# A graph convolution and state-space layer: rotated order of column blocks, and a bias product in bf16

**Profile.** How to read it: one execution, slowest core, us unless ns; L and a number is a source line. 1 busy time by engine, 2 the same in 40 slices (tenths; PEclk the granted TensorE clock), 3 DMA queues, 4 the chain that set the end, 5 groups by cost and what they waited for, 6 DMA issues and landing times.

```text
span 3128.2 us, 40518 instructions
## 1 busy us (share of the span) xinstructions
PE 2950.8 (94%) x12544; PEld 1711.4 (55%) x12544; DVE 2741.5 (88%) x2216; ACT 2456.7 (79%) x2784; POOL 1289.4 (41%) x928
## 2 busy tenths in 40 slices
PE   4999999999999999999999999999999999999865
PEld 3655555555555555555655555555555555555422
DVE  7999999999999999996018999998999989999987
ACT  5899999999999999997457666776767677666642
POOL 2421212222222212222004566665666656566645
PEclk7999999999999999999999999999999999999987
DMA  7488778888787778775667777876777867777531
GB/s 229 155 253 238 241 231 259 246 246 244 239 248 238 239 235 260 237 246 181 192 216 278 292 277 259 313 273 247 289 268 282 291 255 285 266 276 286 207 115 64
DMA packets 315100, 758.29 MB, mean 242 GB/s; under 512 B 14825, under 2 KB 49138, under 8 KB 283250
## 3 DMA queue, kind: packets, MB, share of 16 engines
q1 hardware_dynamic: 314994, 757.20, 73.0%
HBM read 684.79 MB, written 72.35 MB: 242 GB/s over the span
## 4 chain that ended last, share of the span: by engine, by line
ACT 28%; PE 27%; issue 23%; DVE 15%; DMA 2%; POOL 2%; SPq 1%; DVEq 1%; ACTq 0%; POOLq 0%
PE ps_layer L1302 14%; ACT edge L390 9%; ACT edge L384 9%; DVE hs L1231 6%; PE ps_layer L1283 6%; ACT edge L371 5%; ACT edge L378 3%; DMA adj_slot<-in_adj_dram 2%; PE ps_layer L601 2%; DVE hc L1240 1%; DVE ps_layer L1216 1%; DVE conv L1172 1%; PE ps_layer L589 1%; PE ps_layer L1331 1%; POOL whole L957 1%
## 5 line engine op out<-in xcount | busy, mean ns | idle before, releaser
L601 PE MATMUL ps_layer<-edge,msg 128*128 128x512 f32 x2048 | 920.2, 592 | 1.4 <-DVE msg L447 1.4
L1302 PE MATMUL ps_layer<-whole,h 128*128 128x512 f32 x1568 | 740.9, 603 | 0.0
L946 POOL TENSOR_TENSOR y<-y,hc 128x1024 f32<-128x1024 f32 x224 | 528.8, 2361 | 508.9 <-DVE hc L1240 500.1
L1126 ACT ACTIVATE whole<-ps_layer 128x512 f32<-128x512 f32 x784 | 424.4, 594 | 327.4 <-PE ps_layer L1283 304.0
L484 DVE SCALAR_TENSOR_TENSOR edge<-edge 128x2048 f32<-128x2048 f32 x256 | 601.0, 2347 | 75.5 <-ACT edge L390 73.9
L1231 DVE TENSOR_TENSOR_SCAN hs<-da,state,ps_layer 128x512 f32<-128x512 f32 x512 | 626.3, 1264 | 23.9 <-ACT da L1110 8.8
L589 PEld LDWEIGHTS ps_layer<-ident,adj_slot 128*128 128x128 f32 x4096 | 459.7, 142 | 244.7 <-ACT edge L384 131.9
L589 PE MATMUL ps_layer<-ident,adj_slot 128*128 128x128 f32 x4096 | 518.0, 279 | 76.6 <-DVE adj_slot L454 46.7
L601 PEld LDWEIGHTS ps_layer<-edge,msg 128*128 128x128 f32 x2048 | 369.7, 190 | 372.2 <-issue 370.4
L371 ACT ACTIVATE edge<-edge 128x2048 f32<-128x2048 f32 x256 | 493.3, 1927 | 1.9 <-DVE edge L484 1.9
L1283 PEld LDWEIGHTS ps_layer<-ident,adj_slot 128*128 128x128 f32 x3136 | 368.1, 142 | 230.1 <-issue 193.9
(11 more groups left out here) (112 smaller groups left out, 2349.6 us busy)
## 6 DMA issues: line engine op xcount, KB each, us to landing
adj_slot<-in_adj_dram SPq DMA_DIRECT2D x452, 1024.0 KB, 7.6
bc_sb<-bc_rows SPq DMA_DIRECT2D x128, 1024.0 KB, 7.0
rows_turned<-stage SPq DMA_DIRECT2D x60, 1024.0 KB, 9.0
adj_slot<-rows_turned SPq DMA_DIRECT2D x60, 1024.0 KB, 4.9
x_both<-in_x_dram SPq DMA_DIRECT2D x16, 256.0 KB, 8.4
out_dram<-x_both SPq DMA_DIRECT2D x16, 256.0 KB, 2.5
og<-out_dram SPq DMA_DIRECT2D x16, 256.0 KB, 5.1
out_dram<-og SPq DMA_DIRECT2D x16, 256.0 KB, 10.4
```

Of the source, the lines that this page charges most:

```text
L601: ins = nc.tensor.matmul(acc, msg[:, j, :], edge[:, k % EDGES, b * GR:(b + 1) * GR], start=(j == 0), stop=(j == N // P - 1))
L946: nc.gpsimd.tensor_tensor(v, v, hc[:, k % 2], ALU.add).then_inc(y_added, 1)
L1126: nc.scalar.activation(whole[:, k % 2, b, :], bank(b % 2), ACT.Identity).then_inc(kept, 1)
L1302: ins = nc.tensor.matmul(acc, h2[:, j, :], rows, start=first, stop=last)
```

**Timings so far.**

- time, median of 3: 3132.63 us (3131.97 to 3135.61)
- profiled execution: 3130.01 us, span 3128.2 us
- mean granted TensorE clock: 0.974 of full speed
- busy PE, DVE, ACT, POOL: 94%, 88%, 79%, 41% of the span
- adj loads / kept blocks loaded in layer 2: 452 of 1 MB, 7.6 us to landing / 60 of 1 MB, 4.9 us
- chain that ended last: ACT 28%, PE 27%, issue 23%, DVE 15%

**Reference program.**

```python
h = relu(layernorm(x));  x = x + where(adj < 1, exp(-2 (1/adj - 1)**2), 0) @ (h @ W + B)   # layer 1
h = relu(layernorm(x));  x = x + L1(h, adj)                                                # layer 2
def L1(x, adj):
    h = relu(adj @ x @ gcn_w + gcn_b)
    h = (h - mean) * rsqrt(var + EPS) * ln_g + ln_b
    return mamba(h)          # in-projection, 4-tap conv, 16-state scan over rows, gate, out-projection
```

**Patch.** In groups 1 to 15 of layer 2, step k now takes column block (k + 2) mod 16, so the kept blocks are at steps 0, 4, 8 and 12 and lie in slot 0; group 0 keeps its order. The kept blocks themselves, and what layer 1 writes, stay the same. ScalarE no longer waits for the products of two steps back in a step that copies nothing. The bias `gcn_b` is split once, by VectorE, into three bf16 rows whose sum is the float32 bias (value, remainder, remainder of that); SyncE lays them on three partitions, and the product of `ones` with the bias is a three-row bf16 matmul. An increment of a semaphore that nobody awaits is added on SyncE once per group.

```diff
--- before.py
+++ after.py
@@ -51,30 +51,51 @@
 FINAL_AT = 3
 PARAMS = 14
 QUAD = 4
+PARTS = 3
 POOL_ITEM = 1
 RATES = 4
 BANK = 512
 LN_EXP = "natural_log_exp_and_others"
 KEEP = 4
 KEPT = 2
-RAWS = K // KEEP
+KEPT_STEPS = tuple(range(KEPT, K, KEEP))
+RAWS = len(KEPT_STEPS)
 
 
 def raw(g, k):
 
-    return k % KEEP == KEPT and not (isinstance(g, int) and g == 0)
+    return k in KEPT_STEPS and not (isinstance(g, int) and g == 0)
 
 
 def raw_no(g, k):
 
-    return RAWS * (g - 1) + (k + KEEP - 1 - KEPT) // KEEP
+    return RAWS * (g - 1) + sum(step < k for step in KEPT_STEPS)
 
 
 def plain_no(g, k):
 
     if isinstance(g, int) and g == 0:
         return k
-    return K + (K - RAWS) * (g - 1) + k - (k + KEEP - 1 - KEPT) // KEEP
+    return K + (K - RAWS) * (g - 1) + k - sum(step < k for step in KEPT_STEPS)
+
+
+def column(g, k):
+
+    return k if isinstance(g, int) and g == 0 else (k + KEPT) % K
+
+
+def plain2_no(g, k):
+
+    if isinstance(g, int) and g == 0:
+        return k
+    return K + (K - RAWS) * (g - 1) + sum(column(g, step) not in KEPT_STEPS for step in range(k))
+
+
+def raw_at(g, k):
+
+    if k < 0 and isinstance(g, int):
+        g -= 1
+    return raw(g, column(g, k % K))
 
 
 def after(eng, sem, count):
...
@@ -640,7 +661,9 @@
 
     gcn_w_sb = sb("gcn_w_sb", [D, D])
     gcn_b_row = sb("gcn_b_row", [1, D])
-    ones_row = sb("ones_row", [1, P])
+    gcn_b_parts = sb("gcn_b_parts", [1, PARTS, D], BF16)
+    gcn_b_rows = sb("gcn_b_rows", [PARTS, D], BF16)
+    ones_rows = sb("ones_rows", [PARTS, P], BF16)
     ln_g_sb = sb("ln_g_sb", [D, 1])
     ln_b_sb = sb("ln_b_sb", [D, 1])
     w_in_sb = sb("w_in_sb", [D, 2 * DI])
...
@@ -785,11 +811,15 @@
     a_exp = sem("a_exp")
     a_ready = sem("a_ready")
     adj_here = [sem(f"adj2_here{i}") for i in range(SLOTS)]
-    kept_rows = adj_slot[:, KEPT].rearrange("p r c -> p (r c)")
+    kept_rows = [adj_slot[:, slot].rearrange("p r c -> p (r c)") for slot in range(SLOTS)]
+    slot_free = sem("slot_free")
     turned = sem("turned2")
     kept = sem("kept2")
     mm_done = sem("mm2_done")
     at_ready = sem("at_ready")
+    b_part = sem("b_part")
+    b_less = sem("b_less")
+    b_rows = sem("b_rows")
     gcn_ps = sem("gcn_ps")
     gcn_relu = sem("gcn_relu")
     v_own = sem("v_own2")
@@ -886,17 +916,21 @@
             for k in range(K):
                 if product_in(g):
 
+                    c = column(g, k)
                     if isinstance(g, int) and K * g + k < SLOTS:
                         sp.wait_ge(done["turned"], 2 * (K * G + k - SLOTS + 1))
-                    elif raw(g, k):
+                    elif raw_at(g, k - SLOTS):
                         sp.wait_ge(mm_done, K * g + k - SLOTS + 1)
                     else:
-                        back = 3 if isinstance(g, int) and (g == 0 or g == 1 and k < KEPT) else 2
-                        sp.wait_ge(turned, JB * (plain_no(g, k) - back))
-                    if raw(g, k):
-                        sp.dma_start(kept_rows, rows_turned[g, k // KEEP]).then_inc(adj_here[k % SLOTS], 16)
+                        since = sum(not raw_at(g, step) for step in range(k - SLOTS + 1, k))
+                        sp.wait_ge(turned, JB * (plain2_no(g, k) - since))
+                    if not isinstance(g, int) and c == 0:
+                        sp.sem_inc(slot_free, 1)
+                    if raw(g, c):
+                        sp.dma_start(kept_rows[k % SLOTS], rows_turned[g, c // KEEP]
+                                     ).then_inc(adj_here[k % SLOTS], 16)
                     else:
-                        sp.dma_start(adj_slot[:, k % SLOTS], adj_v[g, :, :, k * CW:(k + 1) * CW]
+                        sp.dma_start(adj_slot[:, k % SLOTS], adj_v[g, :, :, c * CW:(c + 1) * CW]
                                      ).then_inc(adj_here[k % SLOTS], 16)
                 if isinstance(g, int) and (g, k) == (0, K // 2):
                     for kept_all in (done["raw_kept0"], done["raw_kept1"]):
@@ -915,6 +949,10 @@
                     sp.dma_start(out_v[g - 3], og[:, :, :]).then_inc(og_kept, 16)
                 if isinstance(g, int) and (g, k) == (0, SLOTS):
                     last_steps["keep"](sp)
+                if isinstance(g, int) and (g, k) == (0, K // 2):
+                    sp.wait_ge(b_part, PARTS)
+                    for n in range(PARTS):
+                        sp.dma_start(gcn_b_rows[n:n + 1, :], gcn_b_parts[:, n, :]).then_inc(b_rows, 16)
                 if k == ROWS_AT + 2 and final_in(g + 1):
                     if isinstance(g, int) and g == 2:
 
@@ -1119,10 +1157,11 @@
 
                         act.wait_ge(done["mm_done"], K * G)
 
-                    after(act, mm_done, K * g + k - 1)
+                    if not raw(g, column(g, k)):
+                        after(act, mm_done, K * g + k - 1)
                 for b in range(JB):
-                    if product_in(g) and not raw(g, k):
-                        act.wait_ge(turned, JB * plain_no(g, k) + b + 1)
+                    if product_in(g) and not raw(g, column(g, k)):
+                        act.wait_ge(turned, JB * plain2_no(g, k) + b + 1)
                         nc.scalar.activation(whole[:, k % 2, b, :], bank(b % 2), ACT.Identity).then_inc(kept, 1)
                     if b == 1 and prep_in(g):
                         prep_mid(g, par, k)
@@ -1142,6 +1181,13 @@
         dve.wait_ge(params, 16 * PARAMS)
         dve.wait_ge(a_exp, 1)
         nc.vector.tensor_scalar(a_sb[:, :, :], a_sb[:, :, :], -1.0, None, ALU.mult).then_inc(a_ready, 1)
+        for n in range(PARTS):
+            after(dve, b_less, n)
+            nc.vector.tensor_copy(gcn_b_parts[:, n, :], gcn_b_row[:, :]).then_inc(b_part, 1)
+            if n + 1 < PARTS:
+                dve.wait_ge(b_part, n + 1)
+                nc.vector.tensor_tensor(gcn_b_row[:, :], gcn_b_row[:, :], gcn_b_parts[:, n, :], ALU.subtract
+                                        ).then_inc(b_less, 1)
 
         def prep(g, par, k, last):
             o = OWN * (g - 1)
@@ -1274,7 +1320,7 @@
         pe.wait_ge(consts, 2)
 
         def turn(g, k, b):
-            n = JB * plain_no(g, k) + b
+            n = JB * plain2_no(g, k) + b
             if b == 0:
                 pe.wait_ge(adj_here[k % SLOTS], 16 * (K // SLOTS * g + k // SLOTS + 1))
 
@@ -1293,13 +1339,14 @@
             if first:
 
                 after(pe, at_ready, g)
-            if raw(g, k):
+            c = column(g, k)
+            if raw(g, c):
                 pe.wait_ge(adj_here[k % SLOTS], 16 * (K // SLOTS * g + k // SLOTS + 1))
-                rows = kept_rows[:, b * GR:(b + 1) * GR]
+                rows = kept_rows[k % SLOTS][:, b * GR:(b + 1) * GR]
             else:
-                pe.wait_ge(kept, JB * plain_no(g, k) + b + 1)
+                pe.wait_ge(kept, JB * plain2_no(g, k) + b + 1)
                 rows = whole[:, k % 2, b, :]
-            ins = nc.tensor.matmul(acc, h2[:, j, :], rows, start=first, stop=last)
+            ins = nc.tensor.matmul(acc, h2[:, c * JB + b, :], rows, start=first, stop=last)
             if b == LATE - 1:
                 ins.then_inc(mm_done, 1)
 
@@ -1309,9 +1356,11 @@
             if k == 2:
                 pe.wait_ge(at_ready, g)
                 after(pe, dt_arg, H * (g - 1))
+                if isinstance(g, int) and g == 1:
+                    pe.wait_ge(b_rows, 16 * PARTS)
                 for r in range(RB):
                     part = misc[:, r * D:(r + 1) * D]
-                    nc.tensor.matmul(part, ones_row[:, :], gcn_b_row[:, :], start=True, stop=False)
+                    nc.tensor.matmul(part, ones_rows[:, :], gcn_b_rows[:, :], start=True, stop=False)
                     ins = nc.tensor.matmul(part, at[:, r * P:(r + 1) * P], gcn_w_sb[:, :],
                                            start=False, stop=True)
                 ins.then_inc(gcn_ps, 1)
```

More of the change, by code:

```diff
@@ L686, in make @@
         nc.gpsimd.memset(one[:, :], 1.0).then_inc(consts, 1)
-        nc.gpsimd.memset(ones_row[:, :], 1.0).then_inc(consts, 1)
-    return {"gcn_w_sb": gcn_w_sb, "gcn_b_row": gcn_b_row, "ones_row": ones_row, "ln_g_sb": ln_g_sb,
+        nc.gpsimd.memset(ones_rows[:, :], 1.0).then_inc(consts, 1)
+    return {"gcn_w_sb": gcn_w_sb, "gcn_b_row": gcn_b_row, "ones_rows": ones_rows,
+            "gcn_b_parts": gcn_b_parts, "gcn_b_rows": gcn_b_rows, "ln_g_sb": ln_g_sb,
             "ln_b_sb": ln_b_sb, "w_in_sb": w_in_sb, "conv_w_sb": conv_w_sb, "conv_b_sb": conv_b_sb,
@@ L707, in layer2 @@
     gcn_b_row = p["gcn_b_row"]
-    ones_row = p["ones_row"]
+    ones_rows = p["ones_rows"]
+    gcn_b_parts = p["gcn_b_parts"]
+    gcn_b_rows = p["gcn_b_rows"]
     ln_g_sb = p["ln_g_sb"]
```

**After the run.** The kernel now needs 0.5% less time.

| | before | after |
|---|---|---|
| time, median | 3132.74 us (3131.97 to 3137.65, 5 runs) | 3117.83 us (3116.34 to 3124.19, 5 runs) |
| ratio, 95% interval | | 0.995 (0.9936 to 0.9964) |
| span of the profiled execution | 3128.2 us | 3116.0 us |

The change makes the kernel 0.5% faster, about 15 us in the medians and 12.2 us between the two profiled spans.

The account below looks back on a forecast made before the run. The prediction took TensorE as the bound where the change acts, with VectorE close behind. It summed 15 us for the bias and 3 us for the rotation to 18 us less, 3115 us, range 3103 to 3130 us.

Parts of the forecast that it names:

- The sum of 18 us: Whole kernel: 15 us from the cheaper bias plus 3 us from the new block order at the seams.
- TensorE as the bound of every group: Layer 2's steady state: TensorE is the bound, busy 192.9 us in 200, with VectorE close behind at 186.8.
- The price of the bias: Bias matmuls: four bf16 per group at 0.132 us, 0.53 us instead of 1.94; saves 1.4 us per group, 22.6 over 16.
- two thirds: Share of the bias's 22.6 us counted as gain, since VectorE has only 13 us in 200 to give: 15 us.
- The rotation at the seam: New block order, between loop passes: TensorE's wait shrinks 0.5 us, six times, 3 us; VectorE's rates wait loses 1 us, overlapping.
- The rotation off the seam: New block order, elsewhere: fewer copies early in the group stand against more in steps 13 to 15, ahead of step sizes.
- its way to a slower kernel: Step 14: four ScalarE copies delay the softplus, 2.2 us at 14 group ends, net +8 us, 3141 us; chance of slower 0.09.

Follow-up runs that it names:

- the bias kernel: The kernel before with the bias as a three-row bf16 matmul and the old order of the blocks: 3114.95 us against 3133.07 us, ratio 0.9936.
- the rotation alone: The whole change (new block order) with the bias back as a one-row float32 matmul: 3128.05 us against 3133.07 us for the kernel before, ratio 0.9985.

**Why the total came out near the forecast, and its steps did not.**

**The main cause.** The change gains at the five places where one pass of layer 2's hardware loop follows another (seams). Timed from one run of a VectorE instruction that comes once per group (the last step of `dt`) to the next, the groups that hold a seam went from 96.6 to 94.6 us on average, 10.3 us in all; the six groups of the loop without a seam became 0.7 us longer each, 4.0 us in all. That is a net gain of 6.3 us in the loop, of the 12.2 us between the profiled spans. The rest lies outside the loop: 3.5 us behind it, 2.9 us of which is TensorE's lower clock falling on other matmuls, and 2.8 us ahead of it, which stay open; the second `dt` came at 1737.1 us in the old kernel and at 1740.5 us in one that differs from it only in the loop, so two executions differ there by as much.

The test of the seams: with four groups in one pass instead of two, and so two seams instead of five, the old kernel took 3114.2 us and the changed one 3117.7 us, so a gain of 15 us turned into a loss of 3.6 us. Fewer seams are not all of that: by themselves they should have left 7 us of gain. Nine groups without a seam were 0.8 us longer with the change, and the two with one no longer gained, 96.1 against 95.6 us, with a stall of TensorE's own of 5.1 and 4.5 us there that the old kernel had at 2.3 and 2.1 us.

**The total.** The forecast was 3115 us, and 3117.8 us was measured. The sum of 18 us was near the 15 us, but by another route than it gave, and about half of what the two traces differ by lies outside the loop. That the total came so near is in part luck.

**The step that failed first: TensorE as the bound of every group.** The forecast read it from TensorE's 192.9 us busy in 200. In a group without a seam VectorE was busy for 88.3 of 90.9 us and waited 0.9 us for others, so it was the bound. This was shown by taking away TensorE's work: with its bias matmuls gone altogether, 1.94 us per group, such a group still took 90.8 us, and with the bf16 bias alone also 90.8 us. TensorE's busy time is modelled from pipelined matmuls and read 90.9 of 90.9 us; what separates the two engines is the list of waits when work is taken away, not the busy share.

**The price of the bias.** The forecast's estimate was 0.13 us for each bf16 matmul and 1.4 us saved per group. The trace after gives 12.6 / 56 = 0.225 us each and 14.5 / 14 = 1.04 us saved per group. Between the bias matmul of one part and that of the next the start times moved from 0.83 to 0.57 us. The matmul count did halve, from 112 to 56, as assumed. The Trainium skill, page "TensorE: Matmul & The Clock Gate", section "Weight-path perf modes — Fast Weight Load (FWL) and DoubleRow", says that the fast weight load needs 128 weights of a type other than float32. The trace is in line with that, as the weight load of this matmul went from 182 to 91 ns on average with the same 128 columns; no run here tells the fast load apart from the change of type itself.

**What of that reached the end.** The forecast let two thirds of the time that TensorE saves shorten every group. In fact the groups without a seam passed on nothing, and the seam groups more than their matmuls' time: with the bias alone the five went from 96.6 to 94.9 us, 1.7 us each for 1.04 us of matmuls. After a seam TensorE is late by a wait of 4.85 us, it then runs for 3.2 us at half the clock, and VectorE waits for the statistics behind the graph convolution (2.4 us, and 1.8 us for the root after it, in the seam group that took 97.9 us). Over the five seams these two waits fell from 14.1 to 5.8 us with the cheap bias. That the bias kernel is 18 us faster in its medians, while its profiled span is 13.5 us shorter, leaves some us unplaced: of the 13.5 us, 8.5 us lie in the seam groups, 2.3 us ahead of the loop, and 2.3 us behind the last `dt`.

**The rotation at the seam.** The forecast said TensorE's wait would shrink by 0.5 us and VectorE's wait for the rates by 1 us, 3 us in all for six seams, of which there are five. At the seam near 2300 us TensorE's wait fell from 4.85 to 3.97 us, near enough. But VectorE's wait for the rates did not fall: it grew from 1.5 to 1.6 us at each of the five seams to 2.4 to 2.6 us at each. What is gone is the wait for the statistics: 11.3 us in six places from 1650 to 2890 us before, 3.0 us in three with the rotation alone, 1.4 us in three with the whole change; and with the rotation alone the five seam groups took 94.2 us. The term was mis-sized: 11.8 us in all, not 3. Why that wait goes with the new order no run shows.

**The rotation off the seam.** The forecast set the copies that now stand in step 14, ahead of the softplus, against fewer copies early in the group, and made the full 2.2 us per group its way to a slower kernel. The direction was right and the size was not: VectorE waits 1.3 us for the softplus, and a group becomes 0.7 to 0.8 us longer, in every trace with the rotation. Six such groups cost 4 us.

**Why the parts don't add up.** The bias alone saved 18 us, the rotation alone 5 us, both 15 us. Both shorten the same wait after a seam, and the rotation's 0.7 us per group without one has to be paid in either case. Whether the rotation on top of the bias loses anything is open: 3117.8 us for both and 3114.95 us for the bias alone have overlapping intervals.

**What to carry to other kernels.**

Before pricing a saved microsecond, lay one instruction that runs once per iteration along the trace and compare the periods: unequal periods show a stall of the loop that an average hides, and equal ones with an engine that never waits show the bound. Where the cost sits at a seam between passes of a hardware loop, putting more iterations into one pass (21 us here, by a change of a few lines) can be worth more than making the work beside it cheaper. And an improvement whose gain lives on such a stall should be measured again once the stall is gone, as it may then be a loss. A run that leaves work out can change the loop in more ways than that: compare its packets of code and the spread of its runs before reading its time.

**What the runs showed of the hardware that was not expected.**

A pass of the loop costs a stall at its end that belongs to no dependency. ScalarE stood idle for 4.2 to 5.1 us at the five seams before and 4.2 to 5.0 us after the change; with eight matmuls per group taken out of TensorE's part of the loop it was TensorE, for 7.4 to 9.5 us.
The traces show code being brought in, as DMA packets of the kind `instruction`. One queue, of 8 KB packets, had 57 of them from 1830 to 2900 us in every kernel with two groups per pass; in the old kernel one of them moved at 2299.9 us, and ScalarE ran again at 2301.6 us. The other, of 16 KB packets, moved none between 1910 and 2870 us in the old kernel, where TensorE never stood idle without a dependency. It moved 49 from 1830 to 2900 us in the kernel without the bias and 39 in both kernels with four groups per pass, and in these three TensorE did stand idle so, at every seam. That the stall is the wait for this code is inferred from the times; no run changed the code's place alone.

The stall costs twice. Before the change the granted clock was 1.00 ahead of the seam near 2300 us and 0.50 for the 3.2 us after it, and eight transposes took 1.97 us there instead of 1.04 us. With the rotation alone the three seam groups whose mean clock was 1.00 took 93.1 to 93.4 us, and the two at 0.98 and 0.96 took 95.3 and 96.0 us. With the whole change and no bias it made no such difference: three at 1.00 took 93.1 us and two at 0.98 took 92.8 us. So the clock's share of a seam's cost is not settled here.
